# A routed expert layer: rows transposed by the loading DMA, with token and gate loaded apart

**Profile.** One profiled execution on the slowest core, in us unless ns is written; L12 is line 12 of the kernel. 1 busy time (PEld: TensorE's weight loads), 2 busy tenths in 40 slices (PEclk: granted clock), 3 DMA queues, 4 the chain that ended last, 5 costly groups with the idle time before them and its releaser, 6 DMA issues.

```text
span 707.1 us, 16395 instructions
## 1 busy us (share of the span) xinstructions
PE 568.5 (80%) x4596; PEld 496.6 (70%) x4597; DVE 486.8 (69%) x1268; ACT 315.3 (45%) x749; POOL 435.6 (62%) x367
## 2 busy tenths in 40 slices
PE   2799598498557301699999999999999999995874
PEld 1688487387346201599999999999999999994653
DVE  6236958858756856677777777777777777776466
ACT  1245355364352201145555555554444444446464
POOL 2001266766767667376667777777777677766764
PEclk9999789699675555699999999999999999998797
DMA  7991352542542376456666677766666667701785
GB/s 242 326 309 33 116 158 94 174 177 76 184 157 89 132 241 209 121 88 109 111 119 111 117 117 113 122 112 109 112 112 111 112 111 115 117 15 27 242 262 186
DMA packets 81777, 98.76 MB, mean 140 GB/s; under 512 B 12720, under 2 KB 67392, under 8 KB 81744
## 3 DMA queue, kind: packets, MB, share of 16 engines
q1 hardware_dynamic: 52560, 64.63, 30.1%
q0 software_dynamic: 29184, 33.74, 27.4%
HBM read 47.54 MB, written 54.95 MB: 145 GB/s over the span
## 4 chain that ended last, share of the span: by engine, by line
PE 64%; DVE 14%; DMA 6%; issue 6%; POOL 5%; ACT 3%; SPq 2%; DVEq 0%; POOLq 0%; ACTq 0%
PE bank L1005 29%; PE bank L1031 15%; PE bank L993 5%; PE bank L878 4%; DMA W<-result_sums 3%; PE bank L835 3%; POOL expert_rows L511 3%; PE bank L844 2%; DVE W L1272 2%; DMA raw<-in_L_ffn_w 2%; PE bank L899 1%; POOL W L574 1%; DVE stage L1259 1%; ACT square_out L662 1%; PE bank L938 1%
## 5 line engine op out<-in xcount | busy, mean ns | idle before, releaser
L554 POOL DMA_INDIRECT result_sums<-wvo,area x160 | 247.1, 1545 | 112.0 <-ACT wvo L738 82.1
L1005 PE MATMUL bank<-area,W 128*128 128x256 f16 x1920 | 236.8, 274 | 2.3 <-DVE area L1432 2.3
L1005 PEld LDWEIGHTS bank<-area,W 128*128 x1920 | 185.1, 98 | 23.0 <-issue 2.5
L511 POOL DMA_INDIRECT expert_rows<-stage,row_i x128 | 125.3, 979 | 68.4 <-issue 38.8
L738 ACT ACTIVATE wvo<-bank,area 128x256 f32<-128x256 f32 x160 | 67.2, 471 | 172.0 <-PE bank L1031 172.0
L1031 PE MATMUL bank<-W,area 128*128 x960 | 117.9, 273 | 2.5 <-DVE area L1424 2.5
L1424 DVE SCALAR_TENSOR_TENSOR area<-area 128x512 f16<-128x512 f32 x80 | 55.4, 692 | 75.1 <-ACT area L745 59.5
L1031 PEld LDWEIGHTS bank<-W,area 128*128 128x128 f16 x960 | 93.8, 98 | 13.8 <-issue 3.0
L1442 DVE TENSOR_SCALAR area<-bank,wqk 128x256 f32<-128x256 f32 x160 | 70.0, 479 | 8.5 <-PE bank L1005 0.5
L754 ACT ACTIVATE area<-bank,wqk 128x256 f32<-128x256 f32 x160 | 67.1, 471 | 14.9 <-PE bank L1005 12.4
L494 POOL TENSOR_TENSOR rstd_both<-var_eps,pow_half 128x8 f32<-128x8 f32 (+1 forms) x21 | 30.5, 1451 | 69.2 <-DVE var_eps L1140 57.2
(11 more groups left out here) (167 smaller groups left out, 711.2 us busy)
## 6 DMA issues: line engine op xcount, KB each, us to landing
area<-expert_rows SPq DMA_DIRECT2D x80, 258.0 KB, 3.1
raw<-in_L_ffn_w SPq DMA_DIRECT2D x32, 256.0 KB, 3.5
result_sums<-zero_rows SPq DMA_DIRECT2D x2, 4096.0 KB, 20.9
W<-result_sums SPq DMA_DIRECT2D x32, 256.0 KB, 5.5
expert_rows<-zero_rows SPq DMA_DIRECT2D x17, 258.0 KB, 2.9
X<-in_L_attn_x SPq DMA_DIRECT2D x8, 512.0 KB, 5.3
raw<-in_L_ffn_w SPq DMA_DIRECT2D x32, 128.0 KB, 3.6
out<-W SPq DMA_DIRECT2D x8, 512.0 KB, 3.2
```

Of the source, the lines that this page charges most:

```text
L511: pool.indirect_dma_start(rows, bass.IndirectOffsetOnAxis(ap=row_i[:, side, j * TOP + k:j * TOP + k + 1], axis=0), stage[:, j % 2, k, :], ...
L554: pool.indirect_dma_start(sums[c % 2], bass.IndirectOffsetOnAxis(ap=tiles[:, c, r, TOKEN:TOKEN + 1].bitcast(U32), axis=0), y_t[:, c % 2, r ...
L1005: last = pe.matmul(to[:, f * T:(f + 1) * T], W[:, bass.ds(at + (w_part * W1PART + h * O + half * D + f * P), P)], utp[:, c % 2, (2 * u_par ...
```

**Timings so far.**

- median of 3 runs: 710.79 us (709.17 to 712.95)
- profiled execution: 708.84 us, span 707.1 us
- TensorE matmul busy: 568.5 us, 80%
- VectorE busy: 486.8 us, 69%
- ScalarE busy: 315.3 us, 45%
- GpSimd busy: 435.6 us, 62%
- share of the chain by engine: PE 64%, DVE 14%, DMA 6%

**Task.**

```python
x = x + layernorm(attn(layernorm(x)))          # attention between the 256 features
t = rmsnorm(layernorm(x)) * norm_w
vals, idx = top_k(t @ gate_w.T + gate_b, 4)
G = zeros.at[arange(M)[:, None], idx].set(softmax(vals))
h = einsum('mh,eoh->emo', t, w1) + b1          # 16 experts, 512 x 256
a = minimum(h[..., ::2], 7.0)
b = clip(h[..., 1::2], -7.0, 7.0)
act = a * sigmoid(1.702 * a) * (b + 1.0)
y = einsum('emi,edi->emd', act, w2) + b2       # 256 x 256
delta = einsum('me,emd->md', G, y)
x = x + layernorm(x_in + delta)                # x_in: the layer's normalised input
```

**Patch.** The row load becomes a transposing DMA of the 256 x 512 float16 part of the rows, which writes the turned rows to a slot of SBUF (8 slots) and waits for the first layer of the step that used the slot last. Token and gate, 8 bytes of each row, are loaded by a second DMA into `notes`; it waits for the scatters of the step that used the slot last. TensorE's transposes and VectorE's copy (`turn_rows`, `rows_out`) are gone, and the matmuls read the slot. TensorE's turn of the loop is now first and second half of step q, then the second layer of step q-1. ScalarE now does `high` of step q-1, `gelu` of step q and `scale_result` of step q-2, in this order; VectorE does `low` of q-1 and `activate` of q.

```diff
@@ -88,10 +88,11 @@
     STEPS = -(-(N * TOP // T + E - 1) // RING) * RING
     ROUNDS = STEPS // RING
 
-    FIRST, SECOND, SCALE = 1, 2, 3
+    SECOND, SCALE = 1, 2
     GELU_MAX = LIMIT / (1.0 + math.exp(-ALPHA * LIMIT))
     ROW = D + 2
     TOKEN, GATE = D, D + 1
+    NOTE_TOKEN, NOTE_GATE = 0, 1
     W1PART = C * O
     W2PART = C * D
     WE = 2 * (W1PART + W2PART)
@@ -187,10 +188,11 @@
         tile_f = sb("tile_f", [P, E])
         tile_i = sb("tile_i", [P, E], I32)
         step_no = sb("step_no", [1, STEPS])
+        notes = sb("notes", [P, RING, 2, ROW - D])
         pad_f = sb("pad_f", [1, E + 1])
         pad_base = sb("pad_base", [1, E + 1])
 
-        AREA = max(4 * TB * D + 2 * D, RING * 2 * ROW + 10 * 2 * D)
+        AREA = max(4 * TB * D + 2 * D, RING * 2 * D + 4 * 4 * D)
         area = sb("area", [P, AREA])
 
         def views(sizes, of=area, dt=F32):
@@ -214,9 +216,9 @@
         table = area[0:1, 2 * TB * D:2 * TB * D + STEPS * E].rearrange("p (s e) -> p s e", e=E)
         step_e, step_t, step_x = (
             area[0:1, 2 * TB * D + STEPS * (E + n):2 * TB * D + STEPS * (E + n + 1)] for n in range(3))
-        tiles, utp, g_t, b_t, act_t, act_hl = views([RING * 2 * ROW] + 5 * [4 * D])
-        tiles = tiles.rearrange("p (c r n) -> p c r n", c=RING, r=2)
-        utp, act_hl = (v.bitcast(F16).rearrange("p (r n) -> p r n", r=2) for v in (utp, act_hl))
+        utp, g_t, b_t, act_t, act_hl = views([RING * 2 * D] + 4 * [4 * D])
+        utp = utp.bitcast(F16).rearrange("p (c k n) -> p c k n", c=RING, k=2 * C)
+        act_hl = act_hl.bitcast(F16).rearrange("p (r n) -> p r n", r=2)
         g_t, b_t, act_t = (v.rearrange("p (r n) -> p r n", r=2) for v in (g_t, b_t, act_t))
 
         got, part, ffn, scaled_t, fin, gate_rows = views(
...
@@ -415,9 +416,11 @@
             def load_tile(m, c):
                 at = sp.value_load(step_row[0:1, bass.ds(m * RING + c, 1)], min_val=0, max_val=ROW_MAX)
 
+                wait(sp, hb_done, m * RING + c - RING + 1)
+                sp.dma_start_transpose(utp[:, c], rows[bass.ds(at, T), 0:D].bitcast(F16)).then_inc(tile_loaded[c], 16)
                 wait(sp, result_sent[c], 32 * m)
-                sp.dma_start(tiles[:, c], rows[bass.ds(at, T), :].rearrange("(r p) w -> p r w", p=P)).then_inc(
-                    tile_loaded[c], 16)
+                sp.dma_start(notes[:, c], rows[bass.ds(at, T), D:ROW].rearrange("(r p) w -> p r w", p=P),
+                             allow_slow_non_contiguous=True).then_inc(notes_loaded[c], 16)
 
             for c in range(RING):
                 load_tile(0, c)
@@ -552,7 +555,8 @@
                     pool.wait_ge(y_ready, 2 * (m * RING + c) + r + 1)
                     apart(pool)
                     pool.indirect_dma_start(
-                        sums[c % 2], bass.IndirectOffsetOnAxis(ap=tiles[:, c, r, TOKEN:TOKEN + 1].bitcast(U32), axis=0),
+                        sums[c % 2],
+                        bass.IndirectOffsetOnAxis(ap=notes[:, c, r, NOTE_TOKEN:NOTE_TOKEN + 1].bitcast(U32), axis=0),
                         y_t[:, c % 2, r * D:(r + 1) * D], None, bounds_check=last_token, oob_is_err=False,
                         compute_op=ALU.add).then_inc(result_sent[c], 16)
 
@@ -732,11 +736,12 @@
             def scale_result(m, q, c):
 
                 act.wait_ge(y_done, q + 1)
+                act.wait_ge(notes_loaded[c], 16 * m + 16)
                 back, before = divmod(c - 2, RING)
                 wait(act, result_sent[before], 32 * (m + back + 1))
                 for r in range(2):
                     act.activation(y_t[:, c % 2, r * D:(r + 1) * D], bank[6 + c % 2][:, r * D:(r + 1) * D], ACT.Copy,
-                                   scale=tiles[:, c, r, GATE:GATE + 1]).then_inc(y_ready, 1)
+                                   scale=notes[:, c, r, NOTE_GATE:NOTE_GATE + 1]).then_inc(y_ready, 1)
 
             def high(q, c):
 
@@ -757,13 +762,13 @@
 
             def step(m, c):
                 q = m * RING + c
+                if live(q - SECOND):
+                    high(q - SECOND, c - SECOND)
+                if live(q):
+                    gelu(q, c)
                 if live(q - SCALE):
                     back, of = divmod(c - SCALE, RING)
                     scale_result(m + back, q - SCALE, of)
-                if live(q - SECOND):
-                    high(q - SECOND, c - SECOND)
-                if live(q - FIRST):
-                    gelu(q - FIRST, c - FIRST)
 
             bias_out()
             act.activation(square_out[0:1, 0, 0:1], square_out[0:1, 1, 0:1], ACT.Gelu_apprx_sigmoid)
@@ -982,18 +987,6 @@
             pe.wait_ge(tables_ready, 1)
             pe.wait_ge(bias_cols_ready, 1)
 
-            def turn_rows(m, q, c):
-
-                pe.wait_ge(tile_loaded[c], 16 * m + 16)
-                wait(pe, u_copied, q - 1)
-                to = bank[c % 2][:, :].bitcast(F16)
-                for r in range(2):
-                    of = tiles[:, c, r, 0:D].bitcast(F16)
-                    for k in range(4):
-                        last = pe.transpose(to[:, k * T + r * P:k * T + (r + 1) * P], of[:, k * P:(k + 1) * P],
-                                            ident16[:, :])
-                last.then_inc(u_turned, 1)
-
             def first(to, c, half):
 
                 at = start_of(c)
@@ -1004,12 +997,12 @@
                             n += 1
                             last = pe.matmul(to[:, f * T:(f + 1) * T],
                                              W[:, bass.ds(at + (w_part * W1PART + h * O + half * D + f * P), P)],
-                                             utp[:, c % 2, (2 * u_part + h) * T:(2 * u_part + h + 1) * T],
+                                             utp[:, c, 2 * u_part + h, :],
                                              start=(n == 1), stop=(n == 3 * C))
                 return last
 
-            def first_a(q, c):
-                pe.wait_ge(u_copied, q + 1)
+            def first_a(m, q, c):
+                pe.wait_ge(tile_loaded[c], 16 * m + 16)
                 wait(pe, gelu_done, q - 1)
                 first(bank[2 + c % 2], c, 0).then_inc(ha_done, 1)
 
@@ -1040,14 +1033,11 @@
 
             def step(m, c):
                 q = m * RING + c
-                if live(q - FIRST):
-                    first_a(q - FIRST, c - FIRST)
                 if live(q) and c % LOADS == 0:
                     pe.load(starts[c:c + LOADS], step_at[0:1, bass.ds(q, LOADS)])
                 if live(q):
-                    turn_rows(m, q, c)
-                if live(q - FIRST):
-                    first_b(q - FIRST, c - FIRST)
+                    first_a(m, q, c)
+                    first_b(q, c)
                 if live(q - SECOND):
                     second(q - SECOND, c - SECOND)
 
...
@@ -1425,12 +1415,6 @@
                                          scalar=A_SCALE / H_SCALE, in1=act_hl[:, c % 2, 0:2 * D],
                                          op0=ALU.mult, op1=ALU.subtract).then_inc(low_ready, 1)
 
-            def rows_out(q, c):
-
-                dve.wait_ge(u_turned, q + 1)
-                wait(dve, hb_done, q - 1)
-                dve.tensor_copy(utp[:, c % 2, :], bank[c % 2][:, :].bitcast(F16)).then_inc(u_copied, 1)
-
             def activate(q, c):
 
                 dve.wait_ge(gelu_done, q + 1)
@@ -1455,9 +1439,7 @@
                 if live(q - SECOND):
                     low(q - SECOND, c - SECOND)
                 if live(q):
-                    rows_out(q, c)
-                if live(q - FIRST):
-                    activate(q - FIRST, c - FIRST)
+                    activate(q, c)
 
             dve.wait_ge(bias_cols_ready, 1)
             for c in range(RING):
...
```

More of the change, by code:

```diff
@@ L250, in moe_block @@
         tile_loaded = [sem(f"tile_loaded{i}") for i in range(RING)]
+        notes_loaded = [sem(f"notes_loaded{i}") for i in range(RING)]
         result_sent = [sem(f"result_sent{i}") for i in range(RING)]
@@ L307, in moe_block @@
         bias_cols_ready = sem("bias_cols_ready")
-        u_turned = sem("u_turned")
-        u_copied = sem("u_copied")
         ha_done = sem("ha_done")
@@ L1062, in _ @@
             pe.wait_ge(y_ready, 2 * STEPS)
-            for read in (gelu_done, clipped, u_copied):
+            for read in (gelu_done, clipped):
                 pe.wait_ge(read, STEPS)
```

**Effect.** Change in run time: -4.6%.

The kernel after takes 678.13 us (median of 4, 675.21 to 679.72) against 709.98 us before on the same chip: a ratio of 0.9542, 95% interval 0.9496 to 0.9588. It is 31.9 us faster. The profiled execution took 675.21 us, its span is 673.4 us. The 750 us that was predicted did not come, and the time lies on the side that had the smaller chance.

What follows compares the result with a forecast made beforehand. The prediction took the DMA engines to bound the expert stage: scatters 2.0, transposing load 1.8 to 3.6, token and gate 0.45 to 0.9 us. It took 4.9 us a step, 40 us more, forecasting 750 us, between 673 and 900.

Steps and rivals of the forecast that it cites:

- VectorE's copy: Expert stage, behind the transposes: the copy is removed with them and was claimed to be off the chain.
- 80 x 0.45 = 36 us less: Expert stage, TensorE: removing 0.45 us of transposes gives 3.93 us a step, if nothing else came to bound it.
- the price of the DMA: Expert stage, DMA engines: their summed work was put at 4.2 to 6.5 us a step, against 4.38.
- The transposing load: Row load, expert stage: four times as many packets, of 256 bytes, at half or full 56 ns, 1.8 to 3.6 us a step.
- The load of token and gate: Second DMA of each step: 256 added packets of 8 bytes, put at 0.45 to 0.9 us.
- The sum: DMA work a step: scatters 2.0, transposing load 1.8 to 3.6, token and gate 0.45 to 0.9, together 4.2 to 6.5 us.
- the prediction's rival case: Expert stage: transposing costs no more than a plain load, TensorE bounds at about 3.95 us, kernel near 677 us; chance 0.38, shared with smaller gains.
- the rival's sum of 3.4 to 3.8 us: DMA work a step in the rival, with the transposing load at the plain load's 0.94 us.
- "The second layer one step behind should not stall": TensorE's order: under 3.93 us of VectorE and ScalarE work stands between the layers, while TensorE has a step of other matmuls.
- the fear that the transposing load delays the scatters and these the buffers: Expert stage: scatters landing later than their 3.8 us would delay the result buffers, of which there are two.

**Why the kernel became faster, and where the prediction went wrong.**

**The main cause.** TensorE bounds the expert stage before and after (busy 320.00 of 320 us and 278.10 of 280 in it), and the change takes 0.45 us of transposes out of each of its 80 steps: 4.375 to 3.947 us a step by the issues of row loads, 34 us. With the eight transposes put back on TensorE and all the rest of the change kept, the kernel took 709.16 us, ratio to the kernel before 0.999 (0.9959 to 1.0022): all 31.9 us are gone again. The prediction had this mechanism and its size right, "80 x 0.45 = 36 us less", as the case in which nothing else bounds the step. It gave that case, at about 677 us, the smaller chance, and 678.13 us was measured.

**The step that failed: the price of the DMA.** The prediction forecast 750 us because it summed the DMA engines' work to 4.2 to 6.5 us a step, took 4.9 of that as the new length of the step, and so saw the engines in TensorE's place as the limit. Two of the three terms of the sum were far off, and with them the sum:

- The transposing load was put at 1.8 to 3.6 us, as four times as many packets at half or all of the 56 ns that a packet of a kilobyte took. The number of packets was right, near 1024 a load. But one took 19 ns, a third of 56, so the load keeps the engines busy for 1.24 us alone.
- The load of token and gate was put at 0.45 to 0.9 us. It takes 0.27. In the stage both loads together take 1.76 us a step, where the prediction had 2.25 to 4.5.
- The sum is 1.85 (scatters, 46.8% of 3.947 us, put at 2.0) + 1.76 = 3.6 us, under TensorE's 3.93, where the prediction's lowest figure was 4.2.

A packet of a quarter of the bytes was given half to all of the price, with no row of a short packet to show it. The rows in hand gave a lower bound as well, price in proportion to bytes, 0.94 us for the load; the range of the sum left that end out, and 1.24 lies between it and the lowest figure used.

**A share of 1.0 isn't a wall.** The prediction took the engines' summed work, where it passes the length of the step, as the new length of the step. With every load transposed twice the DMA share stood at 1.12 to 1.20, so a share of 1 is no limit by itself. That kernel took 714.26 us in one run, with steps of 4.49 us where the prices measured here add up to 4.6 (1.85 + 2 x 1.24 + 0.27). It doesn't prove the rule, though: SyncE's queue, which issues the loads one after the other, needed 3.98 us for the three issues of a step before any scatter ran and 4.49 in the stage, without a wait, so the issuing set the step. Whether the engines themselves can bound this stage stays open.

**That transposing costs no more than a plain load** was the condition of the prediction's rival case. The Trainium skill, Advanced Engine Details and Errata, X-Bar Transpose (TRN2), states it as a rule. The measurement differs: with no scatter running, a transposing load takes 1.24 us of the engines and a plain one 0.99, with token and gate in it. In the stage the load queue's share is 28.3% with a plain load of the same bytes and 44.7% with the transposing one, both with token and gate, some 0.65 us of DMA time a step more; a load lands in 3.9 us instead of 3.1. It didn't matter for the time: with the plain load the kernel took 675.37 us, ratio 0.951 (0.9454 to 0.9565), against 0.9542 (0.9496 to 0.9588). The price was hidden, not absent. That the rival's sum of 3.4 to 3.8 us holds the measured 3.6 is luck: it put the row load too low, at 0.94 us, and the load of token and gate too high.

**"The second layer one step behind should not stall"** was right, with 0.4 us to spare in the step that was looked at: TensorE is busy 278.10 of 280 us in the stage. What the prediction didn't see is that this order is needed for the whole gain. With the second layer two steps behind again, the kernel took 690.22 us, ratio 0.9733 (0.9666 to 0.9799). There ScalarE, whose scaling needs a buffer that a scatter still holds, waited 101.0 us for scatters instead of 58.6. TensorE got gaps and ended its part of the stage 3.0 us later in the profiled execution, and the scatters ended later still, so that the sums were read 12.2 us behind the last matmul instead of 8.3. With one of a step's two scatters left out in that order the gaps were gone and the ratio was 0.9398 (0.9335 to 0.946); with both scatters and a plain load they were gone too, at 0.9549 (0.9474 to 0.9625), and ScalarE waited only 29.3 us. So the fear that the transposing load delays the scatters and these the buffers was sound as a mechanism. In the old order it costs some 13 us (0.9733 against 0.9549), in the new one no more than the runs can tell (0.9542 against 0.951). Why one order bears late scatters better than the other, when the scaling has the same place behind the second layer in both, wasn't settled.

**What was given back.** At the end of the stage 2.3 us are lost, since the scatters trail: 8.3 us instead of 6.0 from the last matmul to the first load of the sums.

**VectorE's copy** of 0.68 us a step was off the path, as predicted: it is gone in the kernel with the transposes put back, and that one is as slow as before.

**What to carry to other kernels.**

Where one engine has no gap in a stage, time taken off it is gained up to the next limit, and work can be moved to the DMA engines if they have room for it and the queue that issues it has time; find the price of a new kind of transfer where it runs alone, at the start of a stage, before summing it from packets of another size. Where a price is a guess, give the cheap end of it a place in the range: here the load took 1.24 us, between 0.94 in proportion to bytes and the 1.8 to 3.6 of a price per packet. After such a gain look at what waits on what: here ScalarE waits for scatters in place of TensorE, so a change that delays the scatters is the next to cost time, as it did with the second layer two steps behind.

**What the runs showed of the hardware that was not expected.**

- A transposing load of 256 KB had near 1024 packets of 256 bytes, 19 ns each while nothing else ran, 1.24 us of the 16 engines. A plain load, with token and gate in it, had 272 packets, 256 of them of a kilobyte, 56 ns each on average in the stage, and took 0.99 us before any scatter ran.
- SyncE's queue took 1262 ns (median) to issue one transposing load, and 373 ns for a plain one of the same rows. The issue stood off the path, with steps of 3.95 us. With rows transposed twice it was on it: the issues of a step, with the short time between them, took 3.98 us before any scatter ran and 4.49 in the stage.
- The DMA share of the profile can pass 1.0: it stood at 1.12 to 1.20 with rows transposed twice.
- GpSimd's issue of a scatter, 1544 ns on average before, came to 1625 after and 1663 with the second layer two steps behind (320 to 560 us of each). The shortest stayed at 1534 ns before and after, and the longest went from 1640 to 2047; what lengthens single issues wasn't tried.
